# Merging four work streams by one repeated order instead of a start, a middle and an end order

**Profiler page.** The page is one execution under the profiler, slowest core; times in us unless marked ns, Lnnn a source line. Parts: engine busy times, 40 slices in busy tenths (PEclk is TensorE's granted clock), DMA queues, the critical chain, the costliest instruction groups (busy, mean ns, idle before and its releaser), DMA issues.

```text
span 2223.8 us, 43505 instructions
## 1 busy us (share of the span) xinstructions
PE 2016.6 (91%) x14511; PEld 1736.2 (78%) x14735; DVE 1566.6 (70%) x5410; ACT 1312.2 (59%) x2084; POOL 123.5 (6%) x268
## 2 busy tenths in 40 slices
PE   4589999999999999999999999999999999999887
PEld 3478887888878888778888777888777888877776
DVE  4467777767677677777766777767777766776764
ACT  3356656666665765655666666665655665656433
POOL 1000000000000000000000000000000000000000
PEclk8799999999999999999999999999999999999989
DMA  5564455545555455545545455555555545554440
GB/s 198 159 180 141 143 158 173 151 151 181 158 152 164 126 171 174 170 151 166 149 152 167 149 168 168 145 158 180 164 161 171 171 123 174 162 171 146 136 143 25
DMA packets 217606, 347.52 MB, mean 156 GB/s; under 512 B 29139, under 2 KB 115443, under 8 KB 217364
## 3 DMA queue, kind: packets, MB, share of 16 engines
q1 hardware_dynamic: 217364, 344.37, 50.7%
HBM read 285.51 MB, written 58.79 MB: 155 GB/s over the span
## 4 chain that ended last, share of the span: by engine, by line
PE 63%; DVE 12%; DMA 9%; issue 6%; SPq 6%; ACT 4%; DVEq 0%; POOL 0%; ACTq 0%; POOLq 0%
PE pD L451 42%; PE pX L666 8%; DMA out<-res 7%; PE pS L451 7%; SPq L293 5%; DVE x_scores L1157 3%; PE pC L451 3%; PE pD L456 2%; DVE x_scores L943 2%; ACT gelu_out L763 2%; DVE res L946 2%; ACT hid L763 1%; PE pC L686 1%; DVE res L940 1%; DVE hid L940 1%
## 5 line engine op out<-in xcount | busy, mean ns | idle before, releaser
L1157 DVE CUSTOM_DVE_ANT_0 x_scores<-pS,bias_ring 128x256 f32<-128x256 f32 x1024 | 391.1, 420 | 215.3 <-PE pS L451 200.9
L763 ACT ACT_TABLE_LOAD x345 | 442.6, 1283 | 34.5 <-PE pD L451 27.4
L763 ACT ACTIVATE probs<-pX 128x512 f32<-128x512 f32 x512 | 304.8, 595 | 263.2 <-PE pX L666 258.4
L666 PE MATMUL pX<-ident,x_scores 128*128 128x128 f32 x2048 | 325.4, 282 | 52.4 <-DVE x_scores L943 49.5
L666 PEld LDWEIGHTS pX<-ident,x_scores 128*128 128x128 f32 x2048 | 235.3, 143 | 123.9 <-DVE x_scores L943 92.6
L943 DVE TENSOR_SCALAR x_scores<-x_scores,row_max 128x256 f32<-128x256 f32 x1024 | 315.6, 351 | 18.3
L451 PE MATMUL pS<-k_stack,q_stack 96*128 96x256 f32 x1024 | 305.8, 381 | 4.2 <-DMA k_stack<-k_spill 4.2
L451 PE MATMUL pD<-x,raw 128*128 128x256 f32 x1024 | 245.6, 383 | 1.8 <-ACT gelu_out L763 1.0
L451 PE MATMUL pD<-raw,gelu_out 128*128 128x256 f32 x1024 | 241.6, 379 | 0.0
L451 PEld LDWEIGHTS pS<-k_stack,q_stack 96*128 96x128 f32 x1024 | 199.3, 195 | 22.7
L451 PEld LDWEIGHTS pD<-raw,gelu_out 128*128 128x128 f32 x1024 | 189.6, 190 | 23.7 <-issue 0.4
(11 more groups left out here) (152 smaller groups left out, 3679.7 us busy)
## 6 DMA issues: line engine op xcount, KB each, us to landing
bias_ring<-in_fside SPq DMA_DIRECT2D x512, 256.0 KB, 3.4
raw<-in_experts SPq DMA_DIRECT2D x128, 512.0 KB, 6.5
q_spill<-hid SPq DMA_DIRECT2D x96, 256.0 KB, 3.3
k_spill<-hid SPq DMA_DIRECT2D x96, 256.0 KB, 3.3
q_stack<-q_spill SPq DMA_DIRECT2D x128, 192.0 KB, 3.3
k_stack<-k_spill SPq DMA_DIRECT2D x64, 384.0 KB, 5.3
x_nat<-in_x SPq DMA_DIRECT2D x32, 256.0 KB, 7.6
norm<-in_expert_rows SPq DMA_DIRECT2D x32, 256.0 KB, 7.5
```

What stands on the lines that cost most here:

```text
L666: last = e.transpose(pX[:, k, t * P:(t + 1) * P], x_scores[:, u % NX, t, k * P:(k + 1) * P], ident[:, :])
L763: return e.activation(o, i, func, bias=bias, scale=scale)
L1157: e.tensor_tensor_reduce(x_scores[:, xn, t, :], pS[:, t, :], bias_ring[:, n, t, :], 1.0, -3.4e38, ALU.add, ALU.max, row_max[:, xn, t:t + 1 ...
```

**Old kernel.**

| | us |
|---|---|
| median of 3 runs | 2229.15 (2225.57 to 2230.72) |
| the profiled execution | 2225.57, span 2223.8 |
| TensorE matmul busy | 2016.6 (91%) |
| TensorE weight load busy | 1736.2 (78%) |
| VectorE busy | 1566.6 (70%) |
| ScalarE busy | 1312.2 (59%) |
| GpSimd busy | 123.5 (6%) |
| mean granted TensorE clock | 0.975 |

**Reference program.**

```python
x = rotate(x, theta, phi)                                       # wide
h = gelu(x @ Wi[expert] + bi); x = ln(x + h @ Wo[expert] + bo)  # wide
x = ln(x + branch[condition](x)) * gamma + beta                 # front (2 or 3 matmuls, gelu)
x = ln(x) * (1 + scale(t)) + shift(t)                           # front
q, k, v = x @ Wq + bq, x @ Wk + bk, x @ Wv + bv                 # front
p = softmax(where(mask, -inf, q @ k.T / 4 + bias[item, head]))  # attention, 16 heads
x = x + (p @ v) @ Wo + bo                                       # tail
x = x + gelu2((ln(x) * g2 + beta2) @ W1) @ W2                    # tail (256 -> 1024 -> 256)
```

**Change tried.** FIRST, LAST and OUTSIDE are gone. ORDER, which before was repeated 25 times between FIRST and LAST, is now repeated 36 times. In the first repetitions the letters f, h and r are dropped as often as SKIP says for the engine; letters of a stream that has ended do nothing. Two waits of VectorE in the rotation count on the semaphore dve_front instead of dve_wide. All steps and their contents stay.

```diff
-FIRST = {
-    "PE": (
-        "gggggggggfffffgfgfggfgggfgghfhhfhhhhffhhgfhhghhhghhhggfhhfhhghhhfhhhghhghhghhfhhhhfhhhhfhfhfhhhh"
-        "gfrhrhgrhghghhhrgfhhhrghhfhhrhhghhhfhgghhrhhrhhhfhhhfrhhrhhfhhrffhhhghfghhrrhhghrhrhhhhgrghhghhr"
-        "ghhhfhhhrfhhrfhhrhhhghhhrrhhgrhhfhhrhfhhhfrhfhrrhhfhhrfhhhhrhrhrrhhfrhfhh"),
...
-    "SP": (
-        "ggggggffgffghggfhhhhhghhfghhfghhhfgghhhfhhhfhghhhgfhhhfhfhghgghhfhhhrhhhhgfhhhfhhfhfhhggfhghhfhh"
-        "hrghhhhfhhfhh"),
-}
 ORDER = {
     "PE": "gfhghhrghhghhfghhghhhhgghhghhrrhhhfhhhfrfrhhrfhhfhrhhrhhhrhhrrhhfrhfhh",
     "ACT": "rhrrhrrhffhrhgfhgrhghhgrhhghhfhhfhfrhfhrhh",
...
     "SP": "fhhfhhhhhhhgfgggrhghhhhfhhf",
 }
-LAST = {
-    "PE": (
-        "ghhhgfhhghhrhhhghhhfhhggghhghhhrrhfhhhfhhrffghhfghhrrhhhhgghhghhghhhghrfhhgrhhfghhfrhhhhhhrrhhfh"
-        "rfhrhhhhhhfrhhrrffhhfhhrhhhhrfhhhhrhhfhhrhhfrhhrhhrhhhhhhfhhrhhrhhhhhhrrhhrrhhrhhhhhhhhhhrhhhhhh"
-        "rhhrhhrhhhhhhrhhrhhrhhhhhrhrhrhrhhhrhhhrhhhrhhhhhrhhhhrhhhhhrhrrhhrhhhhrh"),
...
-}
-OUTSIDE = 7
+
+SKIP = {"PE": (2, 56, 27), "ACT": (4, 33, 28), "DVE": (5, 31, 32), "POOL": (0, 0, 2), "SP": (3, 20, 3)}
...
+            skip = dict(zip("fhr", SKIP[engine]))
             next(extra, None)
-            for letter in FIRST[engine] + ORDER[engine] * (NB - OUTSIDE) + LAST[engine]:
-                next(streams[letter], None)
+            for _ in range(NB + 4):
+                for letter in ORDER[engine]:
+                    if skip.get(letter):
+                        skip[letter] -= 1
+                    else:
+                        next(streams[letter], None)
...
-                step(last, "dve_wide")
-                step(tt(xg, xg, cos_b, ALU.mult), "dve_wide")
+                step(last, "dve_front")
+                step(tt(xg, xg, cos_b, ALU.mult), "dve_front")
```

More of the change, by code:

```diff
@@ L63 @@
 }
-LAST = {
-    "PE": (
-        "ghhhgfhhghhrhhhghhhfghhggghhghhrrhfhhhfhhrffghhfghhrrhhhhgghhghhghhhghrfhhgrhhfghhfrhhhhhhrrhhfh"
-        "rfhrhhhhhhfrhhrrffhhfhhrhhhhrfhhhhrhhfhhrhhfrhhrhhrhhhhhhfhhrhhrhhhhhhrrhhrrhhrhhhhhhhhhhrhhhhhh"
-        "rhhrhhrhhhhhhrhhrhhrhhhhhrhrhrhrhhhrhhhrhhhrhhhhhrhhhhrhhhhhrhrrhhrhhhhrh"),
[L69 to L76, removed]
-}
-OUTSIDE = 7
+SKIP = {"PE": (2, 56, 27), "ACT": (4, 33, 28), "DVE": (5, 31, 32), "POOL": (0, 0, 2), "SP": (3, 20, 3)}
 WIDE, BANK = 0, {"y1": 1, "narrow": 0, "deep0": 0, "deep1": 1, "deep2": 0, "x2": 1, "q": 1, "k": 1, "v": 1}
```

**Outcome.** The kernel now needs 1.1% more time.

The kernel after takes 2251.89 us (median of 4, 2249.42 to 2255.89) against 2228.48 us (2225.57 to 2230.72) before: a ratio of 1.0107, 95% interval 1.0088 to 1.0127, so 1.1% slower. The forecast was 2238 us.

What follows compares the result with a forecast made beforehand. TensorE was taken as nearly full in the middle, so only its idle time in the first and last about 200 us could move: 2229 + 8 + 3 - 2, about 2238 us, between 2222 and 2264.

Steps and rivals of the forecast that it cites:

- That the middle keeps its time: Middle of the run, same order until item 30, TensorE busy nine tenths or more: time should stay unchanged.
- Ahead of head 0 up to 4 us are given back: Start, before the first score: k_stack wait of 4.2 us and earlier spills may return 0 to 4 us; summed as -2.
- Seven bare heads cost 8 us: First ten heads: fewer other TensorE steps between attention steps, seven heads without filler at about 1.1 us each, plus 8 us.
- Three more bare heads at the end cost 3 us: Last 50 heads: longer runs of attention steps without other TensorE steps between, three more such heads, plus 3 us.
- The way to the other side: Dense start hides nothing; earlier spills and wide steps kept for the drain win 6 us: 2223 us; faster given 0.22.

**Why the prediction was right in its direction and too small.**

The prediction was 2238 us, 9 us more than the 2229 us of before; 2251.89 us was measured, inside the range of 2222 to 2264 us, but 23.4 us above the 2228.48 us of before instead of 9.

**The main cause** is that the repeated order, cut to the start, fills TensorE's waits up to head 56 worse than the hand-made start order did: 18.4 of the 25.1 us between the two spans were lost there, 7.4 in the last 64 heads and the tail, and the 392 heads between took 1626.2 us before and 1625.5 us after. With only the end changed the kernel was slower by a ratio of 1.0043 (1.0021 to 1.0065), with only the start changed by 1.0101 (1.0053 to 1.0148).

**That the middle keeps its time** was right, to 0.7 us.

**"Ahead of head 0 up to 4 us are given back"** is the step that failed most: 7.4 us were lost there. The prediction counted steps: TensorE has 18 wide and 9 front steps ahead of the first score in both orders, and "only turning the second item's input moves behind the q projection". That reading of the strings was wrong. Seven of item 1's nine wide steps moved: the turning and the first matmul step stood ahead of the q projection, two more ahead of the k projection and three ahead of the v projection; now none stands ahead of q, only the turning ahead of k and three more ahead of v. Nor did it ask which steps fill a wait. Before, the wide matmuls of item 1 begin at 72.6 us, right after the turning of item 0's x2, and run while ScalarE and VectorE prepare the projections. After, they stand behind the q and k projections and begin at 88.0 us. Head 0 starts 7.4 us later. The wait for k_stack, the transfer that brings the keys of the scores (4.2 us), did vanish, but nothing was won: before, the wide matmuls ended at 94.1 us and the wait followed; now they end near 105 us and hide a transfer that landed at 101.6 us, itself 3.5 us later than before. That the order ahead of head 0 sets its start was shown by putting it back alone, on all engines: head 0 was in time again (41.7 us after the load of item 1's input, 48.7 with the new start), and the ratio was 1.0060 instead of 1.0101, though with overlapping intervals (1.0037 to 1.0083 and 1.0053 to 1.0148). That within this order it is the wide matmuls is read from the traces; no kernel moved them alone. That lateness at head 0 is not made up was shown by the opposite kernel, with the order ahead of head 0 alone new: ratio 1.0052 (1.0035 to 1.0069), every later stretch as before. The obvious suspect, the later rotation of item 1, was wrong: with it moved back alone (VectorE's rotation, TensorE's turning, ScalarE's copy) head 0 came no more than 0.9 us earlier (ratio 1.0118, 1.0070 to 1.0166).

**"Seven bare heads cost 8 us"** was right in size: heads 0 to 16 took 6.9 us longer (7.7 in the pair of kernels with only the start and only the end changed). With the old order of these 16 heads put back alone, they took 57.4 us instead of 64.0 and the ratio was 1.0048 (1.0028 to 1.0068) where it had been 1.0101 (1.0053 to 1.0148), on two chips. That the size came out is in part luck, for only half of it is the idle time that the prediction priced: 3.1 us idle, and 3.8 us in which the same matmuls ran longer because the granted clock was 0.84 instead of 0.92. In the ten microseconds from 125 us TensorE was busy for 5.41; the granted clock was 0.70 there and 0.62 in the next ten, though TensorE was busy for 9.24 of those. In one item's q and k projections, a few microseconds apart, one can see the two levels, 1.2 and 2.4 GHz (the timeline of the kernel after):

```profile
137.83 0.41 PE L425 MATMUL pD<-xb_hi,w_hi 128*128 128x256 f32 x1
...
143.71 0.28 PE L425 MATMUL pD<-xb_hi,w_hi 128*128 128x256 f32 x1
```

The Trainium skill, "TensorE: Matmul & The Clock Gate", Part 1, says that "the default state is throttled, and activity releases the throttle". By that sentence a thin stretch is paid twice, as idle time and as a slow start of what follows, and these windows agree: 0.70 and 0.62 around 135 us, 1.00 from 145 us on.

**Not in the sum at all** was the stretch of items 2 and 3. Heads 32 to 56 took 5.4 us longer after (6.3 in the pair), with 8.2 us of TensorE idle instead of 5.8 and 3.0 us more busy time. It stayed (102.2 us) where the old order was put back for the first 16 heads alone, and went (95.7 us) where all steps from head 0 on were in the old order, so it comes from the order from head 16 on. Which steps of it was not taken apart.

**"Three more bare heads at the end cost 3 us"** had the right place and less than half the size: the last 64 heads and the tail took 7.4 us longer. TensorE's work in the last 276.4 and 283.8 us is the same (240.0 and 240.3 us busy); what differs is where it lies. In the windows from head 504 to the end, before and then after:

```profile
2164.90:2223.80 58.90, 45.65 (x339) 39.06 (x340) 28.96 (x86) 19.05 (x34) 0.88 (x2) 0.90 0.09 28
```

```profile
2188.20:2248.90 60.70, 40.49 (x283) 33.66 (x281) 25.68 (x81) 14.86 (x27) 0.88 (x2) 0.86 0.09 27
```

Before, LAST kept 5.2 us more of TensorE's work for these last 59 us, in which idle time is there anyway: 13.3 us idle before, 20.2 after, 7.0 more. Among the last 20 attention steps stand 6 tail steps in LAST and 2 in the repeated order. The turns' wait for the subtractions, in the same windows, before and then after:

```profile
PE pX L666 <- DVE x_scores L943: 2.0, 4, 0.7
```

```profile
PE pX L640 <- DVE x_scores L917: 7.5, 6, 2.0
```

The prediction counted bare runs over the last 50 heads, where the two orders balance (68 and 66 steps of other streams; the 47 and 48 that it gave belong to the last 40 heads), instead of asking how much work each leaves for the last chain. That the new end costs time was shown by changing it alone (ratio 1.0043, 1.0021 to 1.0065). That it does so in this way is read from the two traces; no run took the end apart.

**The way to the other side**, that the start hides nothing and the earlier spills win 6 us, did not come: the first spill was issued at 85.3 us where before had 85.0 us, the spill of the keys at 92.1 us instead of 87.7 us, and head 0 was later, not earlier.

In sum the prediction had -2 (ahead of head 0), +8 (first heads) and +3 (end); the traces show +7.4, +6.9 with -1.3 and +5.4 behind it, and +7.4.

**What to carry to other kernels.**

In a software pipeline of in-order queues, equal counts of steps ahead of a point do not mean equal time: look for each wait in the start and ask which step fills it in each order. A steady order cut to the start and the end leaves the filler where the steady state wants it; here the fill of the first 56 heads cost 18 us and the drain 7 us of 2229, and lateness at the head of a chain that TensorE bounds is kept to the end. At the end count the work that each order leaves for the last, latency-bound chain, not the bare runs in front of it.

**What the runs showed of the hardware.**

Behind a thin stretch of TensorE the full one ran slower too: over heads 0 to 16 the granted clock went from 0.92 to 0.84 and TensorE's busy time for the same matmuls from 47.3 to 51.1 us, as much as the added idle time. On one chip the 392 middle heads, with the same order, took 1634 to 1645 us where the other traces showed 1625 to 1630 us, and the kernel before ranged from 2226 to 2248 us there; a change of a few microseconds could be placed only by stretches of the trace that hold the same work.
